# Attention scores in strict alternation, and a softmax denominator inverted over two chunks

## The chip, the cores and the metric

The kernel runs on one core of one Trainium2 chip. The metric is the device time of a whole execution in microseconds (us), the median of the runs of one kernel. The kernel before takes 3074.24 us (three runs, 3073.7 to 3077.11).

## The reference

One transformer layer (conditioned norm, attention, gated network) on two sequences of 2048 tokens with 512 features; its result is added to its input. Cut to what matters:

```python
def norm(x, t, gw, gb, bw, bb):          # conditioned RMS norm
    g = (t @ gw.T + gb)[:, None, :]; b = (t @ bw.T + bb)[:, None, :]
    return g * x * rsqrt(mean(x * x, -1) + 1e-6) + b

def attention(x, Wq, Wk, Wv, Wo):        # 16 heads of 32 features
    q, k, v = (x @ Wq.T), (x @ Wk.T), (x @ Wv.T)
    p = softmax(einsum('blhd,bmhd->bhlm', q, k) / sqrt(32))
    return einsum('bhlm,bmhd->blhd', p, v) @ Wo.T

x1 = x + attention(norm(x, t, g1..., b1...), Wq, Wk, Wv, Wo)
y  = x1 + (silu(h @ gate.T) * (h @ hid.T)) @ out.T      # h = norm(x1, t, g2..., b2...)
return x + y
```

The kernel keeps single precision by splitting operands into a high and a low part and multiplying three times.

## The kernel before

**Stages.** First the norm and the projections to queries, keys and values, stored in scratch memory; then attention; then the output projection with the gated network. The change touches attention alone, which lies between about 327 and 1904 us of the span.

**Attention's loop.** It has 32 chunks (`STAGES`; the last is `LAST` = 31). A chunk is 512 queries (`CH`) of a group of four heads (`HG`) against all 2048 keys. It is cut into 8 periods (`PERIODS`), each two tiles of 128 keys. In a period TensorE does:

- 8 "exp" score matmuls (`scores_T`, L1235), transposed scores, keys on partitions. Each writes one of three banks of `sT`; ScalarE turns it into `prob` with an exponential (L786). A matmul may start when the exponential that read its bank three matmuls earlier is done (`s_before`). The last one of a chunk is an exception: it takes bank 1 and so waits for the exponential two matmuls before it, the sixth of period 7.
- 8 "max" score matmuls (`scores`, L1246) for a later chunk, queries on partitions. Each writes one of four slots of `smax` (`MSLOTS`); VectorE reduces it to a row maximum (L958), which frees the slot. The maxima of chunk c+1 are finished in period 6 of chunk c (`negate`), transposed on TensorE at the start of period 7 (`transpose_max`, L1253), copied to `rows` (`copy_rows`, L973) and sent by a DMA on SyncE's queue (`send_rows`) into the row that makes the exponentials subtract the maximum.
- 8 matmuls with the values (`times_v`, L1264; each leaves two records in the trace), for the probabilities of the period before.

The table `ORDER` says in which turn the 16 score matmuls of a period stand on TensorE. Engines run their instructions in the order of the program, each waiting at its head for semaphores; nothing else orders the work.

**The denominator.** GpSimd adds the probabilities of each pair of key tiles (`add_half`, L391, two halves per period), and DMAs that accumulate (L400) gather the sums in `total`. In period 3 (`DEN_PERIOD`) of the next chunk TensorE sums them over partitions into an `smax` slot (`denominators`, L1275, after `times_v`). VectorE copies the slot to `den_sb` (`copy_den`, L980) and inverts it in four pieces (`invert`, L986), one at the end of each of periods 4 to 7. GpSimd multiplies the chunk's output by it at the end of that chunk (`normalize`, L407), SyncE stores it (`store_o`). `den_sb` has one buffer: `copy_den` waits for the normalisation before it (`o_ready`). ScalarE copies a chunk's output out of PSUM (`evacuate`, L758) after period 0 of the next chunk.

**The last chunk** has no maxima to compute. In the "max" turns of its periods 2 to 5 stand matmuls of the output projection of the first token block (`first_o`, L1354). VectorE first splits that block (`split_o`, L991 and L993).

Of the kernel before, what the change touches and what calls it, by code (L numbers as in the profile page):

```python
# [46 lines left out]
def layer(nc, xT, cT, wT, modT, mod_bias, woT, w_blocks, ones_in, ident_in, qk_scr, v_scr, o_scr,  # L47
# [20 lines left out]
    MSLOTS = 4  # L68
    SUMS = 3
    MOVED = PERIODS - 2  # L70
    ORDER = ("max", "exp", "max", "exp", "exp", "max", "exp", "max", "max", "max", "exp", "exp",
             "max", "exp", "max", "exp")
    QUARTER = MT // HG
    TILES = 4
    DEN_PERIOD = 3
# [18 lines left out]
    with ExitStack() as ctx:  # L94
# [209 lines left out]
        def left(c):  # L304
            return STAGES - 1 - c
# [25 lines left out]
        with nc.Block() as block:  # L331

            @block.gpsimd
            def _(pool):
# [59 lines left out]
                def move_sum(c, j):  # L394

                    pool.wait_ge(pair_added, 2 * (c * PERIODS + j + 1))
                    if j >= 4:
                        landed(c, j - 2)
                    pool.sem_inc(pair_settled, 1)
                    pool.dma_start(total[:, c % 2, j % 2, :, :],  # L400
                                   pair_sum[:, (c * MOVED + j - 2) % SUMS, :, :],
                                   accum_op=ALU.add).then_inc(total_in[j % 2], 16)
# [7 lines left out]
                def chunk(c):  # L410
                    for j in range(PERIODS):
                        add_half(c, j, 0)
                        if j > 2:
                            move_sum(c, j - 1)
                        elif j == 0 and c > 0:
                            move_sum(c - 1, PERIODS - 1)
                        add_half(c, j, 1)
                        if j == PERIODS - 1 and c > 0:
                            normalize(c - 1)

                for c in range(STAGES):
# [38 lines left out]
            def _(sp):  # L460
# [150 lines left out]
                def chunk(c):  # L611
                    if c > 0:
                        sp.wait_ge(sT_ready, c * EXPS)
                    if left(c) >= 3:
                        load_q(c + 3)
                    if c // CPB + 1 < STAGES // CPB:
                        load_k(c // CPB + 1, c % CPB)
                        if c % CPB == 0 and c > 0:
                            sp.wait_ge(pv_done, c * MT)
                        load_v(c // CPB + 1, c % CPB)  # L620
                    if left(c) >= 1:
                        send_rows(c + 1, max_item(c))
                    if c == LAST - 2:
                        for part_n in range(2):
                            sp.dma_start(wo_part[:, part_n, :, :].bitcast(F32),
                                         wo_scr[part_n].rearrange("p (k n) -> p k n", k=KT)
                                         ).then_inc(wo_in, 16)
                        load_o(0)
                    if c == LAST - 1:
                        load_y(0, 0)  # L630
                    if c > 0 and c < LAST:
                        store_o(c - 1)

                for c in range(CPB):
                    project_chunk(c)
# [233 lines left out]
            def _(dve):  # L869
# [158 lines left out]

                def last_chunk():

                    split_o(0)
                    dve.wait_ge(x_loaded[0], 16)
                    take_o(0, TAIL)
                    take_o(1, TAIL + 1)
                    copy_den(LAST - 1, TAIL + 2, (TAIL + 2) % MSLOTS)
                    for piece in range(QT):
                        invert(piece, TAIL + 2)
                    split_o(1)
                    take_o(2, TAIL + 3)
                    take_o(3, TAIL + 4)  # L1040
                    sum_squares(0)
                    invert_root(0)
                    scale_x1(0)

                def chunk(c):
                    item = first_item(c)
                    rest = left(c)
                    at = 0
                    for p in range(PERIODS):
                        if p == PERIODS - 1 and rest >= 1:  # L1050
                            copy_rows(c + 1, item + at, (item + at) % MSLOTS)
                            at += 1
                        for x in range(p * PER, (p + 1) * PER):
                            if x < REST and rest >= 1:
                                reduce(item + at, (item + at) % MSLOTS, EARLY + x)
                                at += 1
                                if x == REST - 1:
                                    negate(c + 1, item + at - 1)
                            elif x >= REST and rest >= 2:
                                reduce(item + at, (item + at) % MSLOTS, x - REST)  # L1060
                                at += 1
                        if p == DEN_PERIOD and c > 0:
                            copy_den(c - 1, item + at, (item + at) % MSLOTS)
                            den_at = item + at
                            at += 1
                        if p >= DEN_PERIOD + 1 and c > 0:
                            invert(p - DEN_PERIOD - 1, den_at)

                dve.sem_inc(smax_free, MSLOTS)
                for k in range(QKV):  # L1070
# [520 lines left out]
```

## Time and profile before

| | us |
|---|---|
| median of the runs (3073.7 to 3077.11) | 3074.24 |
| the profiled execution, its own time | 3065.7 |
| its span | 3063.9 |
| TensorE busy | 3008.4 (98%) |
| VectorE busy | 2037.8 (67%) |
| ScalarE busy | 1393.1 (45%) |
| GpSimd busy | 1647.0 (54%) |

The span is what the profiler's rows cover; the execution's own time is 1.8 us more. PE is TensorE's matmuls and PEld its weight loads (the two overlap), DVE is VectorE, ACT ScalarE, POOL GpSimd, SP SyncE. A busy share near 100% on PE does not say that its matmuls stand as closely as they can, since the records of neighbouring matmuls overlap: the start times have to be read. Times inside the span count from its start; this execution's attention has chunk 13's last period at 1003.63 us, and chunk 14's periods 0 and 1 at 1010.02 and 1015.85 us.

### The profile page before, as it was taken

To read this page: it belongs to the slowest core of one execution; us is meant where nothing else is said; L and a number is where in the kernel's file an instruction comes from. 1 tells how busy PE (TensorE), PEld (TensorE's weight loads), DVE (VectorE), ACT (ScalarE), POOL (GpSimd) and SP (SyncE) were. 2 spreads that over 40 slices of the span, in tenths; PEclk is the share of its full clock that TensorE was granted. 3 is DMA by queue.
4 is the path that set the end of the run, shared out by engine and by line. 5 is a ranking of instruction groups with operands and counts; after the bars stand their busy time and mean duration, and the time that the engine had idled before them with its cause. 6 is when DMAs were issued, how large, how long until landed. Compare 5 with 4: busy or idle time off the path is not lost.

```text
span 3063.9 us, 39260 instructions
## 1 busy us (share of the span) xinstructions
PE 3008.4 (98%) x14960; PEld 2027.3 (66%) x14960; DVE 2037.8 (67%) x2872; ACT 1393.1 (45%) x2504; POOL 1647.0 (54%) x840
## 2 busy tenths in 40 slices
PE   7999999999999999999999999999999999999999
PEld 5778655555555555555555554778888878888887
DVE  4557888888898888889898885743333376333233
ACT  3221567676666666667676665411111132111111
POOL 4300689898998989899898988111121010211110
PEclk9999999999999999999999999999999999999999
DMA  6874578887888888788888778300000231100001
GB/s 223 293 251 172 127 165 180 166 182 164 173 171 171 181 165 183 164 174 171 172 178 166 155 169 205 143 21 21 21 21 21 80 132 43 41 21 21 21 0 55
DMA packets 129282, 396.98 MB, mean 130 GB/s; under 512 B 12368, under 2 KB 29648, under 8 KB 100832
## 3 DMA queue, kind: packets, MB, share of 16 engines
q0 software_dynamic: 30336, 213.92, 33.7%
q1 hardware_dynamic: 98784, 180.91, 19.7%
q8 instruction: 100, 1.64, 0.2%
q14 instruction: 62, 0.51, 0.0%
HBM read 126.06 MB, written 67.11 MB: 63 GB/s over the span
## 4 chain that ended last, share of the span: by engine, by line
PE 90%; DVE 3%; ACT 2%; POOL 2%; issue 2%; DMA 1%; ACTq 0%; POOLq 0%; SPq 0%; DVEq 0%
PE p_bank L1433 22%; PE p2a_smax L1246 16%; PE p2a_sT L1235 15%; PE p2a_o_ps L1264 14%; PE p_bank L1451 11%; PE p_tile L1200 8%; PE p_bank L1396 2%; PE p2a_smax L1275 2%; ACT p2a_prob L786 1%; DMA p2a_total<-p2a_pair_sum 1%; POOL p2a_pair_sum L391 1%; POOL p2a_total L391 1%; DVE p_a L1109 0%; PE p2a_smax L1354 0%; PE p_ss L1187 0%
## 5 line engine op out<-in xcount | busy, mean ns | idle before, releaser
L958 DVE TENSOR_REDUCE p_part<-p2a_smax 128x1 f32<-128x512 f32 x2048 | 1247.6, 678 | 107.5 <-PE p2a_smax L1246 103.7
L786 ACT ACTIVATE p2a_prob<-p2a_sT 128x512 f32<-128x512 f32 x2048 | 1060.8, 602 | 477.2 <-PE p2a_sT L1235 452.7
L391 POOL TENSOR_TENSOR p2a_pair_sum<-p2a_prob 128x1024 f32<-128x1024 f32 x384 | 964.5, 2517 | 147.3 <-ACT p2a_prob L786 146.6
L1246 PE MATMUL p2a_smax<-p2a_kbuf,p2a_qbuf 96*128 96x512 f32 x2048 | 755.4, 411 | 1.9 <-DVE p_part L958 1.5
L1235 PE MATMUL p2a_sT<-p2a_qbuf,p2a_kbuf 97*128 97x512 f32 x2048 | 743.3, 404 | 11.1 <-ACT p2a_prob L786 11.0
L1246 PEld LDWEIGHTS p2a_smax<-p2a_kbuf,p2a_qbuf 96*128 96x128 f32 x2048 | 386.8, 189 | 272.3 <-DVE p_part L958 157.2
L1235 PEld LDWEIGHTS p2a_sT<-p2a_qbuf,p2a_kbuf 97*128 97x128 f32 x2048 | 387.2, 189 | 170.8 <-ACT p2a_prob L786 112.0
L1264 PE MATMUL p2a_o_ps<-p2a_prob,p2a_vbuf 128*32 128x512 f32 x4096 | 495.2, 601 | 0.0
L1106 DVE TENSOR_TENSOR p_act_sb<-p_bank,p_act_sb 128x512 f32<-128x512 f32 x128 | 88.4, 691 | 520.1 <-ACT p_act_sb L819 520.1
L391 POOL TENSOR_TENSOR p2a_total<-p2a_prob 128x1024 f32<-128x1024 f32 x128 | 330.4, 2823 | 173.2 <-ACT p2a_prob L786 173.1
L819 ACT ACTIVATE p_act_sb<-p_bank 128x512 f32<-128x512 f32 x128 | 76.5, 598 | 715.1 <-PE p_bank L1433 715.1
L1433 PE MATMUL p_bank<-p_h,p_hi_even 128*128 128x512 f32 x1024 | 319.6, 394 | 4.4 <-DVE p_h L1018 4.4
L1433 PE MATMUL p_bank<-p_h,p_hi_odd 128*128 128x512 f32 x1024 | 316.0, 390 | 0.0
L1264 PEld LDWEIGHTS p2a_o_ps<-p2a_prob,p2a_vbuf 128*32 128x32 f32 x4096 | 107.2, 109 | 218.0 <-issue 153.4
L1433 PEld LDWEIGHTS p_bank<-p_h,p_hi_even 128*128 128x128 f32 x1024 | 193.7, 189 | 47.4 <-issue 7.2
L1433 PEld LDWEIGHTS p_bank<-p_h,p_hi_odd 128*128 128x128 f32 x1024 | 192.2, 188 | 40.7 <-issue 1.0
L1433 PE MATMUL p_bank<-p_h,p_lo_even 128*128 128x512 f32 x512 | 200.2, 391 | 0.0
L1433 PE MATMUL p_bank<-p_h,p_lo_odd 128*128 128x512 f32 x512 | 199.2, 389 | 0.0
L1200 PE MATMUL p_tile<-p_h,p_w_part 128*128 128x512 f32 x768 | 186.6, 398 | 10.1 <-DVE p_h L911 10.1
L1109 DVE TENSOR_TENSOR p_a<-p_act_sb,p_a 128x512 fp32r<-128x512 f32 x128 | 129.0, 1008 | 92.9 <-ACT p_a L825 92.9
L438 POOL CAST p_hi_even<-p_gu_raw 128x2048 fp32r<-128x2048 f32 x6 | 11.4, 1898 | 324.9 <-PE p_bank L1451 324.9
L400 POOL DMA_DIRECT2D p2a_total<-p2a_pair_sum x192 | 177.7, 925 | 1.5 <-issue 1.5
(100 smaller groups left out, 2736.7 us busy)
## 6 DMA issues: line engine op xcount, KB each, us to landing
p2a_total<-p2a_pair_sum POOLq DMA_DIRECT2D x192, 1024.0 KB, 7.3
qk_scr<-p_out_qk SPq DMA_DIRECT2D x128, 256.0 KB, 3.1
p2a_kbuf<-qk_scr SPq DMA_DIRECT2D x96, 256.0 KB, 11.1
p2a_qbuf<-qk_scr SPq DMA_DIRECT2D x96, 256.0 KB, 5.1
p_gu_raw<-in_w_blocks SPq DMA_DIRECT2D x12, 1024.0 KB, 5.1
p_xc<-in_xT SPq DMA_DIRECT2D x8, 1024.0 KB, 8.3
v_scr<-p_out_v SPq DMA_DIRECT2D x32, 256.0 KB, 2.4
p2a_vbuf<-v_scr SPq DMA_DIRECT2D x32, 256.0 KB, 12.3
```

The costliest lines, as they stand in the source:

```text
L391: pool.tensor_tensor(out, prob[:, at, heads, :], prob[:, at + 1, heads, :], ALU.add).then_inc(pair_added, 1)
L400: pool.dma_start(total[:, c % 2, j % 2, :, :], pair_sum[:, (c * MOVED + j - 2) % SUMS, :, :], accum_op=ALU.add).then_inc(total_in[j % 2], 16)
L786: act.activation(prob[:, i % TILES, h, :], sT[:, s_bank(n), :], ACT.Exp, scale=SCALE).then_inc(exp_done, 1)
L958: dve.tensor_reduce(part[:, k // KC, k % KC:k % KC + 1], smax[:, slot, :], AX_X, ALU.max).then_inc(smax_free, 1)
L1106: dve.tensor_tensor(act_sb[:, pair, :], bank[:, 2 * pair + 1, :], act_sb[:, pair, :], ALU.mult).then_inc(gu_free, 1)
L1109: dve.tensor_tensor(a[:, pair, 1, :], act_sb[:, pair, :], a[:, pair, 0, :].bitcast(F32), ALU.subtract).then_inc(a_ready, 1)
L1200: mm = pe.matmul(tile[:, bank, :], lhs, rhs, start=(kt == 0 and n == 0), stop=(kt == KT - 1 and n == 2))
L1235: pe.matmul(sT[:, s_bank(n), :], kbuf[c // CPB % 2][:, h, i * P:(i + 1) * P], qbuf[c % 4][:, h, :], start=True, stop=True).then_inc(sT_rea ...
L1246: pe.matmul(smax[:, slot, :], qbuf[c % 4][0:ROWS, h, q * P:(q + 1) * P], kbuf[c // CPB % 2][0:ROWS, h, kc * CH:(kc + 1) * CH], start=True, ...
L1264: mm = pe.matmul(o_ps[cols, :], vbuf[c // CPB % 2][:, i, cols], prob[:, i % TILES, h, :], start=(i == 0), stop=(i == MT - 1))
L1433: mm = pe.matmul(bank[:, 2 * (t % 2) + which, :], wp[w][stat][:, gate_up(w, which, kt, ht)], hc[:, mov, kt, :], start=(n == 0), stop=(n == ...
L1451: mm = pe.matmul(bank[:, 4 + f, :], wp[w][stat][:, down(ht, f)], a[:, t % 2, mov, :], start=(ht == 0 and n == 0), stop=(ht == HT - 1 and n ...
```

## The change

The table becomes exp, max, exp, max through the period. The four pieces of the inverted denominator of chunk c - 1, which stood at periods 4 to 7 of chunk c, stand at period 5 of chunk c (piece 0) and at periods 0, 1 and 2 of chunk c + 1 (pieces 1 to 3). `normalize` moves from the end of the next chunk to behind period 2's additions of the chunk after it, and `store_o` from behind the loads and the row transfer to in front of the row transfer, a chunk later. The last chunk normalises the one before it at its end, as before.

```diff
-    ORDER = ("max", "exp", "max", "exp", "exp", "max", "exp", "max", "max", "max", "exp", "exp",
-             "max", "exp", "max", "exp")
+    ORDER = ("exp", "max") * 8
@@ GpSimd, chunk(c)
+                        if j == DEN_PERIOD - 1 and c > 1:
+                            normalize(c - 2)
                         add_half(c, j, 1)
-                        if j == PERIODS - 1 and c > 0:
+                        if j == PERIODS - 1 and c == LAST:
                             normalize(c - 1)
@@ SyncE, chunk(c)
+                    if c > 1:
+                        store_o(c - 2)
                     if left(c) >= 1:
                         send_rows(c + 1, max_item(c))
...
-                    if c > 0 and c < LAST:
-                        store_o(c - 1)
@@ VectorE, last_chunk()
+                    for piece in range(1, QT):
+                        invert(piece, None)
                     split_o(0)
@@ VectorE, chunk(c)
-                        if p >= DEN_PERIOD + 1 and c > 0:
-                            invert(p - DEN_PERIOD - 1, den_at)
+                        if p < DEN_PERIOD and c > 1:
+                            invert(p + 1, None)
+                        if p == DEN_PERIOD + 2 and c > 0:
+                            invert(0, den_at)
```

TensorE, period 7 of a chunk in the kernel before: L1264 the values, L1253 the transposed maxima, L1235 exp matmuls, L1246 max matmuls.

```order
L1264 MATMUL p2a_o_ps<-p2a_prob,p2a_vbuf 32x512 x8
L1253 MATMUL p2a_smax<-p_ident,p_negmax 16x128
L1246 MATMUL p2a_smax<-p2a_kbuf,p2a_qbuf 128x512
L1235 MATMUL p2a_sT<-p2a_qbuf,p2a_kbuf 128x512
L1246 MATMUL p2a_smax<-p2a_kbuf,p2a_qbuf 128x512
L1235 MATMUL p2a_sT<-p2a_qbuf,p2a_kbuf 128x512 x2
L1246 MATMUL p2a_smax<-p2a_kbuf,p2a_qbuf 128x512
L1235 MATMUL p2a_sT<-p2a_qbuf,p2a_kbuf 128x512
L1246 MATMUL p2a_smax<-p2a_kbuf,p2a_qbuf 128x512 x3
L1235 MATMUL p2a_sT<-p2a_qbuf,p2a_kbuf 128x512 x2
```

The same place in the changed kernel, whose lines stand five lower (L1269, L1258, L1240, L1251).

```order
L1269 MATMUL p2a_o_ps<-p2a_prob,p2a_vbuf 32x512 x8
L1258 MATMUL p2a_smax<-p_ident,p_negmax 16x128
L1240 MATMUL p2a_sT<-p2a_qbuf,p2a_kbuf 128x512
L1251 MATMUL p2a_smax<-p2a_kbuf,p2a_qbuf 128x512
L1240 MATMUL p2a_sT<-p2a_qbuf,p2a_kbuf 128x512
```

An exp matmul is now the first of the 16 and a max matmul the last; before it was the other way round, with two exp and three max matmuls in a row in between. The same 16 matmuls stand in every period.

VectorE, from one chunk's row copy (L973) to the next one's in the kernel before: L958 the maxima's reductions, L986 the pieces of the reciprocal, L980 the copied denominator, L964 the negated maxima.

```order
L973 COPY p2a_rows<-p2a_smax 16x128
L958 TENSOR_REDUCE p_part<-p2a_smax 128x1 x8
L986 RECIPROCAL p2a_den_sb<-p2a_den_sb 128x128
L958 TENSOR_REDUCE p_part<-p2a_smax 128x1 x32
L980 COPY p2a_den_sb<-p2a_smax 128x512
L958 TENSOR_REDUCE p_part<-p2a_smax 128x1 x8
L986 RECIPROCAL p2a_den_sb<-p2a_den_sb 128x128
L958 TENSOR_REDUCE p_part<-p2a_smax 128x1 x8
L986 RECIPROCAL p2a_den_sb<-p2a_den_sb 128x128
L958 TENSOR_REDUCE p_part<-p2a_smax 128x1 x4
L964 TENSOR_REDUCE p_negmax<-p_part 128x16
```

The same stretch in the changed kernel (L974, L959, L987, L981, L965).

```order
L974 COPY p2a_rows<-p2a_smax 16x128
L959 TENSOR_REDUCE p_part<-p2a_smax 128x1 x16
L987 RECIPROCAL p2a_den_sb<-p2a_den_sb 128x128
L959 TENSOR_REDUCE p_part<-p2a_smax 128x1 x8
L987 RECIPROCAL p2a_den_sb<-p2a_den_sb 128x128
L959 TENSOR_REDUCE p_part<-p2a_smax 128x1 x8
L987 RECIPROCAL p2a_den_sb<-p2a_den_sb 128x128
L959 TENSOR_REDUCE p_part<-p2a_smax 128x1 x8
L981 COPY p2a_den_sb<-p2a_smax 128x512
L959 TENSOR_REDUCE p_part<-p2a_smax 128x1 x16
L987 RECIPROCAL p2a_den_sb<-p2a_den_sb 128x128
L959 TENSOR_REDUCE p_part<-p2a_smax 128x1 x4
```

No reciprocal stands next to the row copy any more, nor in period 6, where the maxima are negated; three stand in periods 0 to 2.

## Rows read from the trace of the kernel before

**Rows 1.** The page: busy shares, and the granted clock in 40 slices.
```profile
PE 3008.4 (98%) x14960; PEld 2027.3 (66%) x14960; DVE 2037.8 (67%) x2872; ACT 1393.1 (45%) x2504; POOL 1647.0 (54%) x840
...
PEclk9999999999999999999999999999999999999999
```

**Rows 2.** Windows: chunk 14 from period 1 on, chunks 30 and 31 likewise; us, busy, clock, DMA.
```profile
1015.80:1064.70 48.90, 48.69 (x277) 26.62 (x273) 43.22 (x71) 33.75 (x65) 44.36 (x24) 1.00 0.82 173
1798.50:1848.70 50.20, 48.91 (x258) 23.34 (x254) 42.91 (x53) 33.43 (x65) 45.38 (x24) 0.97 0.85 197
1848.70:1903.70 55.00, 51.69 (x269) 25.99 (x265) 17.37 (x15) 33.33 (x60) 46.29 (x23) 0.97 0.76 185
```

**Rows 3.** Timeline of PE, period 1 of chunk 14: start us, us, what.
```profile
1015.85 0.50 PE L1246 MATMUL p2a_smax<-p2a_kbuf,p2a_qbuf 96*128 96x512 f32 x1
1016.18 0.40 PE L1235 MATMUL p2a_sT<-p2a_qbuf,p2a_kbuf 97*128 97x512 f32 x1
...
1019.23 0.39 PE L1246 MATMUL p2a_smax<-p2a_kbuf,p2a_qbuf 96*128 96x512 f32 x1
1019.46 0.42 PE L1235 MATMUL p2a_sT<-p2a_qbuf,p2a_kbuf 97*128 97x512 f32 x1
1019.81 1.92 PE L1264 MATMUL p2a_o_ps<-p2a_prob,p2a_vbuf 128*32 128x512 f32 x16
1021.67 0.50 PE L1246 MATMUL p2a_smax<-p2a_kbuf,p2a_qbuf 96*128 96x512 f32 x1
```

**Rows 4.** Timeline of PE, period 7 of chunk 13 and the next period's start.
```profile
1003.63 0.28 PE L1253 MATMUL p2a_smax<-p_ident,p_negmax 128*16 128x128 f32 x1
1003.66 0.48 PE L1246 MATMUL p2a_smax<-p2a_kbuf,p2a_qbuf 96*128 96x512 f32 x1
...
1007.74 0.49 PE L1235 MATMUL p2a_sT<-p2a_qbuf,p2a_kbuf 97*128 97x512 f32 x1 [0.21 <-ACT p2a_prob L786]
1008.16 1.92 PE L1264 MATMUL p2a_o_ps<-p2a_prob,p2a_vbuf 128*32 128x512 f32 x16
1010.02 0.50 PE L1246 MATMUL p2a_smax<-p2a_kbuf,p2a_qbuf 96*128 96x512 f32 x1
```

**Rows 5.** Timeline of PEld: the weight loads of those two last exp matmuls.
```profile
1019.38 0.19 PEld L1235 LDWEIGHTS p2a_sT<-p2a_qbuf,p2a_kbuf 97*128 97x128 f32 x1 [0.19 <-ACT p2a_prob L786]
1007.74 0.19 PEld L1235 LDWEIGHTS p2a_sT<-p2a_qbuf,p2a_kbuf 97*128 97x128 f32 x1 [0.52 <-ACT p2a_prob L786]
```

**Rows 6.** Timeline of ACT: period 7's fifth and sixth exponential, the evacuation before period 1's.
```profile
1006.60 1.08 ACT L786 ACTIVATE p2a_prob<-p2a_sT 128x512 f32<-128x512 f32 x2
1015.98 0.60 ACT L758 ACTIVATE p2a_o_sb<-p2a_o_ps 128x512 f32<-128x512 f32 x1 [1.01 <-PE p2a_o_ps L1264]
1016.62 1.09 ACT L786 ACTIVATE p2a_prob<-p2a_sT 128x512 f32<-128x512 f32 x2
```

**Rows 7.** Waits of the whole execution: us in total, times, longest.
```profile
PEld p2a_sT L1235 <- ACT p2a_prob L786: 112.0, 493, 2.1
```

**Rows 8.** Timeline of DVE around period 7 of chunk 13, and the copied denominator.
```profile
1003.52 0.94 DVE L986 RECIPROCAL p2a_den_sb<-p2a_den_sb 128x128 f32<-128x128 f32 x1
1004.52 4.85 DVE L958 TENSOR_REDUCE p_part<-p2a_smax 128x1 f32<-128x512 f32 x8
1035.23 0.69 DVE L980 COPY p2a_den_sb<-p2a_smax 128x512 f32<-128x512 f32 x1 [2.33 <-PE p2a_smax L1275]
```

**Rows 9.** Timeline of POOL, additions of periods 2 and 3 of chunk 14.
```profile
1026.69 4.75 POOL L391 TENSOR_TENSOR p2a_pair_sum<-p2a_prob 128x1024 f32<-128x1024 f32 x2 [0.64 <-ACT p2a_prob L786]
1032.52 2.37 POOL L391 TENSOR_TENSOR p2a_pair_sum<-p2a_prob 128x1024 f32<-128x1024 f32 x1 [1.07 <-ACT p2a_prob L786]
```

**Rows 10.** Groups by line: the normalisation; timeline of DVE, the first block's split.
```profile
L407 POOL TENSOR_TENSOR p2a_o_sb<-p2a_o_sb,p2a_den_sb 128x512 f32<-128x512 f32 x32 | 49.6, 1549 | 17.6 <-DVE p2a_den_sb L986 17.6
1838.52 11.42 DVE L993 TENSOR_TENSOR p_h<-p_o_raw,p_h 128x2048 fp32r<-128x2048 f32 x1
1873.90 1.16 DVE L991 CAST p_h<-p_o_raw 128x2048 fp32r<-128x2048 f32 x1
```

## The prediction

> **What bounds the kernel now.** I read the page first: TensorE is busy 98% of the span at nearly the full granted clock [rows 1]. The windows then show the same inside attention: an ordinary chunk takes 48.9 us and PE is busy 48.69 of them, while VectorE has 43.2, ScalarE 33.8 and GpSimd 44.4 us of work [rows 2]. So only two things can change the time: how closely TensorE's matmuls stand, and whether another engine begins to hold them up. For that I read start times in PE's timeline.
>
> An ordinary period is 5.82 us (1015.85 to 1021.67) [rows 3]. The first matmul is followed after 0.33 us, the next fourteen steps up to 1019.46 take 3.28, so 0.234 each, then 0.35 to the values at 1019.81, and 1.86 for these. Period 7 of a chunk is 6.39 us (1003.63 to 1010.02) [rows 4], 0.57 more, and there PE stands still for ScalarE: the last exp matmul starts at 1007.74, where its place at 0.234 a step would be 1003.66 + 0.33 + 14 x 0.234 = 1007.27. Its weight load waited 0.52 us [rows 5].
>
> What it waits for follows from the dependence: as the last of its chunk it needs the period's sixth exponential. The fifth starts at 1006.60, two take 1.08 and one takes 0.60, so the sixth starts at 1007.08 [rows 6]; 0.65 later the weight load starts. The same distance stands in the ordinary case in both timelines: exponentials are 0.49 apart when they wait for nothing (1.09 - 0.60), and the last exp matmul's load, at 1019.38 [rows 5], is 0.15 behind the start of the matmul ahead (1019.23) and costs almost nothing: its matmul still starts at its place and only lasts 0.42 in place of 0.39. A load up to 0.15 late is therefore nearly free. The waits view counts 493 such waits of exp weight loads, 112 us, that mostly cost PE nothing [rows 7].
>
> **Part 1, the order, in period 7.** No matmul is added or removed. The transposition takes 0.03 as now. The first exp matmul then starts at 0.03 and, as the period's first matmul, lasts 0.50 like the ones at 1015.85 and 1021.67 [rows 3]; its exponential starts 0.04 after its end (1016.18 + 0.40 to 1016.62 [rows 3, 6]), so at 0.57. The sixth starts 5 x 0.49 = 2.45 later if every exp matmul is in time. They are: these come at 0.47 a pair, faster than exponentials run, and none stands late as the fifth did behind three max matmuls in a row. So 3.02, plus 0.65, gives 3.67 for the last exp matmul. Its place by the steps is 0.03 + 0.33 + 13 x 0.234 = 3.40, so it waits 0.27. The last max matmul follows after 0.23, at 3.90. The values start 0.07 before the end of the matmul ahead of them in both rows (1019.46 + 0.42 against 1019.81; 1007.74 + 0.49 against 1008.16), and a matmul in time lasts 0.40: 0.33 later, 4.23. With 1.86 for the values the period is 6.09 us against 6.39. That is 0.30 a chunk. Chunks 0 to 29 have such a period 7: 9.0 us. Bounds: 0.10 a chunk (3 us) if the late fifth exponential is not what makes it long, 0.57 (17 us) if the whole wait goes.
>
> A rule of the Trainium skill bears on this ("TensorE: Matmul & The Clock Gate", in its first table and under "The mechanism" of row and column tiling): TensorE's queue can pull a weight load ahead of matmuls in flight, while matmuls keep their order. The rows agree: loads start with the matmul ahead. If it also pulled the last max matmul's load past the waiting exp load, the sum would gain at most some 0.1 a chunk more; no row shows a load passing another.
>
> **Part 2, the order, in ordinary periods.** Exponentials start at 0.54 in place of 0.77, since the exp matmul is first. The fifth starts at 0.54 + 4 x 0.49 = 2.50, which lets the last exp load start at 3.15; its place is one step before its matmul's 0.33 + 13 x 0.234 = 3.37, so 3.14. It is in time, and by the rule of 0.15 has as much in hand. Now a max matmul, in time, is the period's last: it starts at 3.61 as the last one does now, and the values follow 0.33 later instead of 0.35. The period is 5.80. With 6 such periods in 30 chunks that is 180 x 0.02 = 3.6 us. Bounds: nothing, and 0.05 a period, 9 us, if the extra 0.01 at places in the steps go too.
>
> The max side: a reduction now starts at about 0.33 + 0.40 + 0.04 = 0.77 in place of 0.53, and they run 0.60 apart (4.85 for 8) [rows 8]. The last max matmul needs the fourth, which ends at 0.77 + 1.80 + 0.68 = 3.25; its load's place is 3.38. Enough.
>
> **Part 3, period 1.** ScalarE evacuates the previous chunk's output at its start: at 1015.98, and the exponential follows at 1016.62, 0.64 later [rows 6]. Today the exponential could not start earlier anyway; now it could, at 0.54, and the evacuation holds it to between 0.62 (0.13 + 0.49) and 0.77. At the worst the last exp load comes at 0.77 + 1.96 + 0.65 = 3.38, 0.24 late, of which 0.15 is free. Cost 0 to 0.09, taken as 0.05: 30 x 0.05 = 1.5 us lost.
>
> **Part 4, the reciprocals.** Four pieces of 0.94 [rows 8] a chunk, as before. Next to the row copy one goes: at 1003.52 it holds the reductions of period 7 to 1004.52, 0.89 into the period in place of 0.53. What late reductions cost there is inside the 0.30 of part 1. In periods 0 to 2 VectorE has 4.8 + 0.94 = 5.74 of 5.80 us: it fits, and 0.13 remains at the reductions' deadline. The copied denominator (1035.23, 0.69) [rows 8] holds reductions to about 0.8 in period 4, where they now start at 0.77 anyway. Counted as nothing; if the cover in periods 0 to 2 fails, each 0.1 us over costs 0.1 x 3 x 30 = 9 us.
>
> The Trainium skill has a rule against this part ("SBUF — State Buffer", section "Who interferes with whom"): VectorE and GpSimd share a port pair that one instruction holds to its end, and a VectorE operation with two SBUF inputs or a two-port mode is among those that take it. The trace has its like for two inputs: the split at 1838.52 lasted 11.42 us [rows 10]. A reciprocal has one input and lasted 0.94 beside GpSimd's additions, so it doesn't take the pair here, and by this the sum stays.
>
> **Part 5, normalisation and store.** GpSimd's normalisation is 1.55 us [rows 10]. Moved behind period 2's additions, which end at 1026.69 + 4.75 = 1031.44 [rows 9], it ends at 32.99, so the next addition starts 0.5 later than 1032.52; GpSimd has 1.07 idle there. The new danger is its follower: the copied denominator now waits for it, at 1035.23, so 2.2 us remain; behind that copy stand the reductions of period 4, and TensorE waits for them. SyncE's store now waits until then ahead of the row transfer of period 7, far later; the loads in front of it go out about 6 us earlier. In the last chunk SyncE is held behind this store to about 1867, so the load of the second output block goes out there in place of 1850; it is needed at 1873.90 [rows 10], which may slip some us without a matmul behind it. Nothing counted; chunk 30's and 31's periods without max matmuls keep their order.
>
> **The sum.** 9.0 + 3.6 - 1.5 = 11.1 us. I take off 1 for the slack that is nearly zero in parts 2 and 4, so 10. The profiled execution took 3065.7 of its own time, so 3055.7. The median of the runs is 8.5 above the profiled one: 3074.2 - 10 = 3064.2 us.
>
> **Rivals.**
>
> - ScalarE's pace takes the place of the wait. The exp matmuls come every 0.47, exponentials every 0.49, and in part 2 nothing was left over but 0.15. If the last exp matmul is held 0.05 in each of the 180 periods, 9 of the 11 us go: about 3072. For it: the last load is already 0.15 late in ordinary periods. Against: exponentials start 0.23 earlier while the last exp matmul also moves by 0.24, so this distance is what it is today. 20%.
> - The closer spacing gives more: the bounds of parts 1 and 2 half reached, some 10 us more, 3054. 10%.
> - Slower: the copied denominator waits for the normalisation. It decides from the point where GpSimd runs 2.2 us later in period 2 than in rows 9. Then VectorE holds period 4's reductions; 1 us beyond that point is 30 us over the chunks: 3064 + 30 = 3094. For it: GpSimd's work is 44.4 of 48.9 us. Against: the normalisation no longer stands before period 0, where it put the additions behind, and GpSimd idles before period 2's. 5%.
> - Slower: the reciprocals hit the reductions' deadline in periods 0 to 2 or are held by GpSimd, 0.2 us over each time: 18 us lost, 3082. VectorE is nearly full there, but gets that period back. 5%.
>
> **How the numbers follow.** The forecast (gain 6 to 15 us) has 60%, its own range is 3059 to 3068. 0.2% is 6 us, about what a measurement can tell from no change. Faster: 60 + 10 = 70% with 2 off for the edge, 68%. Same: 23%. Slower: 9%. The range of 8 in 10 takes in the larger gain and ScalarE's pace: 3053 to 3074 us.
>
> **What the profile after would show.** Period 7 near 6.1 us, with the last exp matmul waiting about 0.27 for ScalarE and a max matmul behind it; ordinary periods 5.80; period 1 up to 5.87; an ordinary chunk 48.55 in place of 48.9. The copied denominator still at the end of TensorE's sum over partitions (not of GpSimd's normalisation), and reciprocals of 0.94. It would be wrong if ordinary periods came out above 5.82, with exp loads more than 0.15 behind the matmul ahead, or if period 4 grew.

## The result and the profile after

The changed kernel takes 3049.88 us (median of six runs, 3049.23 to 3052.44); the kernel before took 3073.97 in the same comparison (six runs, 3067.02 to 3077.11). The ratio is 0.993 with a 95% interval of 0.9918 to 0.9942: 18 to 25 us faster. The forecast was a gain of 10 us, to 3064.2, with a range of 3053 to 3074: the direction was right, the gain is more than twice the forecast one, and the time lies outside the range.

The profiled executions tell a different story from the medians. The span went from 3063.9 to 3048.3 us, so 15.6 us, not 24. That mismatch is the first thing to explain; the second is why 15.6 and not 10.

The page after, same rows as [rows 1]:

```profile
PE 2996.8 (98%) x14960; PEld 2052.2 (67%) x14960; DVE 2047.2 (67%) x2872; ACT 1365.2 (45%) x2504; POOL 1647.2 (54%) x840
...
PEclk9999999999999999999999999999999999999999
```

Nothing in it says where the time went: TensorE is at 98% as before, with 11.6 us less busy. Start times do. PE's timeline after, period 1 of chunk 14, to be held against [rows 3] (L1240 exp, L1251 max, L1269 the values):

```profile
1008.99 0.50 PE L1240 MATMUL p2a_sT<-p2a_qbuf,p2a_kbuf 97*128 97x512 f32 x1
1009.33 0.40 PE L1251 MATMUL p2a_smax<-p2a_kbuf,p2a_qbuf 96*128 96x512 f32 x1
...
1012.62 0.39 PE L1251 MATMUL p2a_smax<-p2a_kbuf,p2a_qbuf 96*128 96x512 f32 x1
1012.95 1.92 PE L1269 MATMUL p2a_o_ps<-p2a_prob,p2a_vbuf 128*32 128x512 f32 x16
1014.80 0.50 PE L1240 MATMUL p2a_sT<-p2a_qbuf,p2a_kbuf 97*128 97x512 f32 x1
```

The period is 5.81 us, the last matmul is a max one and the values follow it after 0.33. Period 7 of chunk 13, against [rows 4]:

```profile
997.05 0.28 PE L1258 MATMUL p2a_smax<-p_ident,p_negmax 128*16 128x128 f32 x1
997.08 0.48 PE L1240 MATMUL p2a_sT<-p2a_qbuf,p2a_kbuf 97*128 97x512 f32 x1
...
1000.20 0.39 PE L1251 MATMUL p2a_smax<-p2a_kbuf,p2a_qbuf 96*128 96x512 f32 x1
1000.69 0.50 PE L1240 MATMUL p2a_sT<-p2a_qbuf,p2a_kbuf 97*128 97x512 f32 x1
1001.03 0.40 PE L1251 MATMUL p2a_smax<-p2a_kbuf,p2a_qbuf 96*128 96x512 f32 x1
1001.36 1.92 PE L1269 MATMUL p2a_o_ps<-p2a_prob,p2a_vbuf 128*32 128x512 f32 x16
1003.22 0.50 PE L1240 MATMUL p2a_sT<-p2a_qbuf,p2a_kbuf 97*128 97x512 f32 x1
```

The last exp matmul starts 0.49 after the max matmul ahead in place of 0.23, a wait of 0.26 us, and the period is 6.17 us. By the starts of all periods of chunks 1 to 29, means in us (the gains are taken before rounding):

| period | before | after | gain |
|---|---|---|---|
| 0 | 5.82 | 5.78 | 0.04 |
| 1 | 5.82 | 5.81 | 0.02 |
| 2 | 5.82 | 5.80 | 0.03 |
| 3 (with the denominators) | 7.54 | 7.51 | 0.03 |
| 4 | 5.86 | 5.79 | 0.07 |
| 5, 6 | 5.82 | 5.79 | 0.03 each |
| 7 | 6.40 | 6.17 | 0.24 |
| chunk | 48.92 | 48.43 | 0.49 |

Over 29 chunks that is 14.1 of the 15.6 us. Another 0.5 was gained before chunk 1 starts and 1.1 behind attention; chunks 30 and 31 together were the same.

The windows after, chunk 14 from its period 1 on, against the first of [rows 2]:

```profile
1015.20:1063.64 48.44, 48.34 (x275) 27.44 (x274) 43.65 (x72) 32.80 (x65) 44.39 (x24) 1.00 0.83 175
```

VectorE and GpSimd have the same work as before in a shorter chunk, and PE is busy for 48.34 of its 48.44 us.

### The profile page after: what moved, and what is told of

The parts are those of the page before. It is cut to its first block, busy times and chain, and to the rows that moved or that the text cites. A ratio compares the mean times of both kernels' runs of the same rounds, so it can differ in the third digit from the quotient of the medians.

```text
span 3048.3 us, 39260 instructions
## 1 busy us (share of the span) xinstructions
PE 2996.8 (98%) x14960; PEld 2052.2 (67%) x14960; DVE 2047.2 (67%) x2872; ACT 1365.2 (45%) x2504; POOL 1647.2 (54%) x840
## 4 chain that ended last, share of the span: by engine, by line
PE 91%; ACT 4%; DVE 3%; issue 1%; DMA 0%; SPq 0%; ACTq 0%; DVEq 0%
PE p_bank L1438 22%; PE p2a_sT L1240 16%; PE p2a_o_ps L1269 16%; PE p2a_smax L1251 14%; PE p_bank L1456 11%; PE p_tile L1205 8%; ACT p2a_prob L787 3%; PE p2a_smax L1280 2%; PE p_bank L1401 2%; DVE p_a L1114 0%; PE p2a_smax L1359 0%; PE p_ss L1192 0%; DVE p_x_rms L1005 0%; DVE p_sq L879 0%; PE p_bank L1424 0%
## 5 line engine op out<-in xcount | busy, mean ns | idle before, releaser
L959 DVE TENSOR_REDUCE p_part<-p2a_smax 128x1 f32<-128x512 f32 x2048 | 1251.4, 682 | 85.6 <-PE p2a_smax L1251 74.4
L787 ACT ACTIVATE p2a_prob<-p2a_sT 128x512 f32<-128x512 f32 x2048 | 1035.9, 624 | 479.5 <-PE p2a_sT L1240 475.3
L1240 PE MATMUL p2a_sT<-p2a_qbuf,p2a_kbuf 97*128 97x512 f32 x2048 | 843.5, 413 | 7.0 <-ACT p2a_prob L787 4.0
L1251 PE MATMUL p2a_smax<-p2a_kbuf,p2a_qbuf 96*128 96x512 f32 x2048 | 806.0, 396 | 1.7 <-DVE p_part L959 1.3
L1240 PEld LDWEIGHTS p2a_sT<-p2a_qbuf,p2a_kbuf 97*128 97x128 f32 x2048 | 388.8, 190 | 299.9 <-issue 188.6
L1269 PE MATMUL p2a_o_ps<-p2a_prob,p2a_vbuf 128*32 128x512 f32 x4096 | 496.2, 602 | 0.0
L1251 PEld LDWEIGHTS p2a_smax<-p2a_kbuf,p2a_qbuf 96*128 96x128 f32 x2048 | 390.6, 191 | 78.0 <-DVE p_part L959 3.1
L390 POOL TENSOR_TENSOR p2a_total<-p2a_prob 128x1024 f32<-128x1024 f32 x128 | 313.3, 2457 | 191.6 <-ACT p2a_prob L787 191.6
L1269 PEld LDWEIGHTS p2a_o_ps<-p2a_prob,p2a_vbuf 128*32 128x32 f32 x4096 | 107.2, 109 | 246.2 <-ACT p2a_prob L787 166.3
L439 POOL CAST p_hi_even<-p_gu_raw 128x2048 fp32r<-128x2048 f32 x6 | 11.4, 1897 | 324.6 <-PE p_bank L1456 324.6
L1205 PEld LDWEIGHTS p_tile<-p_h,p_w_part 128*128 128x128 f32 x768 | 145.2, 189 | 44.0 <-issue 13.6
```

The source lines that it names most:

```text
L390: pool.tensor_tensor(out, prob[:, at, heads, :], prob[:, at + 1, heads, :], ALU.add).then_inc(pair_added, 1)
L787: act.activation(prob[:, i % TILES, h, :], sT[:, s_bank(n), :], ACT.Exp, scale=SCALE).then_inc(exp_done, 1)
L959: dve.tensor_reduce(part[:, k // KC, k % KC:k % KC + 1], smax[:, slot, :], AX_X, ALU.max).then_inc(smax_free, 1)
L1205: mm = pe.matmul(tile[:, bank, :], lhs, rhs, start=(kt == 0 and n == 0), stop=(kt == KT - 1 and n == 2))
L1240: pe.matmul(sT[:, s_bank(n), :], kbuf[c // CPB % 2][:, h, i * P:(i + 1) * P], qbuf[c % 4][:, h, :], start=True, stop=True).then_inc(sT_rea ...
L1251: pe.matmul(smax[:, slot, :], qbuf[c % 4][0:ROWS, h, q * P:(q + 1) * P], kbuf[c // CPB % 2][0:ROWS, h, kc * CH:(kc + 1) * CH], start=True, ...
```

## The experiments

**Is the longer median a gait of its own?** The runs of the kernel before lie in two groups. Over all comparisons of this study its code ran 91 times: 40 runs at 3063.9 to 3069.5 us (median 3066.7) and 51 at 3071.8 to 3082.8 (median 3074.0), none in between. The text calls them the two gaits; their medians are 7.3 us apart. A copy without any edit was profiled again.

> The kernel before, unchanged. Its six runs so far lie in two groups, 3067 to 3069 us and 3074 to 3077 us; its profiled run took 3065.7. Theory A (the kernel before has two gaits, and its late exp weight loads make it fall into the longer one): the runs of this copy again spread over more than 5 us, and if its profile is of the longer group, ordinary periods or period 7 are longer in it than 5.82 and 6.39 us, by some 8 us over attention. Rival B (the spread comes from outside attention, from the start or from the granted clock): attention takes 1576 us in its profile whatever its time is. Rival C (chance of that chip): the runs lie within 3 us.

Median 3070.34 us, 3063.94 to 3074.91, six of twelve runs in the upper group. Its profile was of the lower one (span 3063.8), with the periods of [rows 3, 4] and chunks of 48.90. Rival C falls. Whether A or B holds this could not say, since the long gait was not in the profile.

**The order alone.**

```diff
-    ORDER = ("max", "exp", "max", "exp", "exp", "max", ...)
+    ORDER = ("exp", "max") * 8
```

> The changed order of the score matmuls alone; reciprocals, normalisation and store stay where they were. Theory A (the order is what gains): period 7 is 6.15 to 6.25 us with its last exp matmul waiting about 0.25, other ordinary periods 5.79, a chunk 48.4 to 48.6, and the time is 3050 to 3053 us with little spread. Rival B (the spread reciprocals are needed for it): periods 4 to 7 stay long, since a reduction now starts 0.24 later in the period and a reciprocal follows it, a chunk is 48.7 or more and the time 3057 to 3062 us.

The median is 3057.59 us (ratio 0.9958, 0.9943 to 0.9973), but the runs are in two groups again: 3049.8 and 3050.8, and four at 3057.1 to 3058.8. The profile, of the lower group, has a chunk of 48.43, period 7 at 6.16 and period 4 at 5.79: all of the changed kernel's gain inside the chunks. So the order alone makes the shorter chunks, and it leaves the second gait, about 8 us, where it was.

**The rest alone**: the changed kernel with the old `ORDER` put back, so spread reciprocals, later normalisation and later store.

> The old order; reciprocals over two chunks, normalisation and store later, as in the changed kernel. Theory A (the order is what gains): period 7 is about 6.32 us, as in chunk 0 of the kernel before, which has no reciprocals, period 4 stays 5.86, the rest 5.82, a chunk 48.85, and the time is 2 to 3 us under the kernel before, with the same spread. Rival B (the normalisation before period 0 or the reciprocals hold the exponentials back): periods 0 and 1 shrink too and the gain is over 8 us.

3063.83 us, eleven runs from 3062.4 to 3065.9 (ratio 0.9981, 0.9972 to 0.999), and none in an upper group. The chunk is 48.86: period 7 fell from 6.40 to 6.33 and nothing else. That agrees with A but for the spread, which A said would stay. So with the old order this part of the change is worth 2 to 3 us (1.7 in the chunks, 2.9 between the medians of this kernel and of the lower group) and, on top, removes the second gait.

**The other strict order.**

```diff
-    ORDER = ("exp", "max") * 8
+    ORDER = ("max", "exp") * 8
```

> The changed kernel with its table turned round: max, exp, max, exp through the period, so strict turns, but the exp matmul is the last of each pair. Theory A (the first matmul of a period being an exp one, and a max one being the last, is half of it; the even spacing the other half): the last exp matmul of period 7 stands at place 16, starts 0.24 later than in the changed kernel, and the values follow 0.42 behind it: period 7 about 6.17 to 6.2, ordinary periods 5.80 to 5.82; 3051 to 3055 us. Rival B (even spacing is all): the same time as the changed kernel, 3050 us, within 1 us. Rival C (only exp first matters): back to 5.82 and 6.3, 3058 us or more.

3052.98 us (3051.5 to 3055.9). Ordinary periods are 5.79 and period 7 is 6.15, as with exp first; only period 4 stays at 5.86, since the maxima's first reduction there again stands behind the copied denominator. What shortens the periods is the even spacing, not which kind comes last: here an exp matmul is the last, in time, and the values follow it after 0.32 as they follow a max one in the changed kernel. Exp first adds the 0.07 of period 4, about 2 us (the spans are 1.4 apart, the medians 3.1).

**The last exp matmul at the last place.** The forecast's main step was that period 7 is long for one reason, the wait for the sixth exponential.

```diff
+    ORDER_LAST = ("exp", "max") * 7 + ("max", "exp")
...
-                        for step in ORDER:
+                        for step in (ORDER_LAST if p == PERIODS - 1 else ORDER):
```

> The changed kernel, but in period 7 of every chunk the last two score matmuls change places: max, then exp. Theory A (period 7 is long only because the last exp matmul waits for the sixth exponential, which is not ready at place 15): the matmul now has place 16, waits at most 0.05 us, and period 7 falls from 6.17 to about 6.03 us, since the values follow 0.42 behind it in place of 0.23 + 0.33; 29 x 0.13 = 4 us off, 3046 us. Rival B (the wait only moves, since a max matmul waits at its place): the same time as the changed kernel, 3050 us.

3044.59 us (3042.6 to 3045.2; ratio 0.9914, 0.9898 to 0.9931 to the kernel before): a version faster than both. PE's timeline of its period 7, last three steps and the next period (L1252 max, L1241 exp):

```profile
997.16 0.66 PE L1252 MATMUL p2a_smax<-p2a_kbuf,p2a_qbuf 96*128 96x512 f32 x2
997.65 0.49 PE L1241 MATMUL p2a_sT<-p2a_qbuf,p2a_kbuf 97*128 97x512 f32 x1
998.07 1.92 PE L1270 MATMUL p2a_o_ps<-p2a_prob,p2a_vbuf 128*32 128x512 f32 x16
999.93 0.50 PE L1241 MATMUL p2a_sT<-p2a_qbuf,p2a_kbuf 97*128 97x512 f32 x1
```

The exp matmul starts 0.26 after the second of the two max ones, so it waits 0.04 at most, and the period is 5.93, less than the 6.03 expected. The values follow 0.42 behind it, as in [rows 4]. The exp matmul starts 3.65 us into the period, in the changed kernel 3.64: ScalarE is no faster. What is saved is the max matmul behind it, 0.34 + 0.33 in place of 0.42.

**What is the second gait?** The forecast had passed by a row: VectorE's subtraction in the split of the first output block, 11.42 us long [rows 10] where the same one for the second block takes 2.29. It has two inputs in SBUF, and GpSimd is at work all that time. In the profile of the kernel before it ended at 1849.94, and TensorE's first output matmul came at 1854.19, 4 us later: no cost. A run in which it lasts longer pays. The first attempt moved the one normalisation that lies in that stretch.

```diff
+                        if j == DEN_PERIOD - 1 and c == LAST:
+                            normalize(c - 2)
-                        if j == PERIODS - 1 and c > 0:
+                        if j == PERIODS - 1 and c > 0 and c != LAST - 1:
                             normalize(c - 1)
```

> The kernel before with one thing changed, once: chunk 29's normalisation on GpSimd stands behind period 2's additions of the last chunk, not at the end of chunk 30. Theory A (the second gait of the kernel before is one stall at one place: VectorE's split of the first output block, 11.42 us long in the profile, waits until GpSimd has a gap between instructions; that gap is 0.1 us wide there, and a run that misses it waits until about 1860 us, 8 us later than TensorE's first output matmul): with the gap widened by the 1.55 us of the normalisation all runs lie at 3062 to 3067 us, and the split ends before 1849. Rival B (the second gait is spread over all the chunks, by the reciprocals or the normalisation at each chunk's end): the runs still lie in two groups, at 3065 and 3073 us.

The remedy failed: 3067.47 us, runs from 3063.6 to 3072.8, four of twelve above 3071. But here the profiled execution was itself one of the long ones (3071.55 us), and it shows the mechanism. VectorE's timeline has the subtraction:

```profile
1838.64 20.38 DVE L995 TENSOR_TENSOR p_h<-p_o_raw,p_h 128x2048 fp32r<-128x2048 f32 x1
```

PE's timeline of the same run (L1237 exp, L1266 the values, L1356 the output matmuls):

```profile
1850.80 1.92 PE L1266 MATMUL p2a_o_ps<-p2a_prob,p2a_vbuf 128*32 128x512 f32 x16
1859.12 0.77 PE L1356 MATMUL p2a_smax<-p_h,p_wo_part 128*128 128x512 f32 x1 [6.40 <-issue]
1859.68 0.63 PE L1237 MATMUL p2a_sT<-p2a_qbuf,p2a_kbuf 97*128 97x512 f32 x1
1860.11 1.05 PE L1356 MATMUL p2a_smax<-p_h,p_wo_part 128*128 128x512 f32 x2
```

The subtraction starts at the usual moment and lasts 20.38 us, to 1859.02. TensorE's output matmul stands at the head of its queue and starts 0.1 later; PE was idle for 6.40 us. Behind it eight steps from one matmul to the next take 0.41 to 0.56 us in place of 0.23 (the first of a period 0.34). The windows of the same trace give TensorE's granted clock there (the third number from the right, a share of full speed):

```profile
1845.00:1852.00 7.00, 6.69 (x37) 2.29 (x41) 7.00 (x1) 5.79 (x12) 7.00 (x5) 1.00 1.05 218
1859.00:1861.00 2.00, 1.88 (x5) 1.52 (x6) 0.02 (x1) 0.60 (x1) 0.00 (x0) 0.50 0.00 0
...
1864.00:1866.00 2.00, 2.00 (x11) 1.12 (x14) 0.51 (x1) 1.75 (x4) 0.00 (x0) 1.00 0.03 8
```

Before the idle stretch it is at the upper of its two levels (2.4 GHz), behind it at the lower (1.2), and later at the upper again. The eight steps take 3.5 us in place of 2.0. So 6.4 of idling and 1.5 of slow matmuls make the 8 us. (This execution's span is only 5.8 longer than that of [rows 1]: it comes to the stall 1.5 us earlier, its values matmuls at 1850.80 against 1852.34.) Neither A nor B of the first experiment was right: the stall lies inside attention, but at one place. A long run of the unedited kernel was never profiled; that its upper group is this stall follows from this profile and from the later edits that remove it. GpSimd in the same stretch:

```profile
1838.75 4.71 POOL L391 TENSOR_TENSOR p2a_pair_sum<-p2a_prob 128x1024 f32<-128x1024 f32 x2
1843.40 0.89 POOL L400 DMA_DIRECT2D p2a_total<-p2a_pair_sum  x1
1844.01 2.69 POOL L391 TENSOR_TENSOR p2a_pair_sum<-p2a_prob 128x1024 f32<-128x1024 f32 x1
1846.35 2.67 POOL L391 TENSOR_TENSOR p2a_total<-p2a_prob 128x1024 f32<-128x1024 f32 x1
1848.77 1.10 POOL L400 DMA_DIRECT2D p2a_total<-p2a_pair_sum  x1
1849.38 7.48 POOL L391 TENSOR_TENSOR p2a_total<-p2a_prob 128x1024 f32<-128x1024 f32 x3
```

Its additions follow one another without a gap until 1856.9, and VectorE finishes 2.2 us after that, about the subtraction's own length. GpSimd's timeline in the profile of the kernel before shows the same:

```profile
1838.62 4.68 POOL L391 TENSOR_TENSOR p2a_pair_sum<-p2a_prob 128x1024 f32<-128x1024 f32 x2
...
1846.18 1.59 POOL L407 TENSOR_TENSOR p2a_o_sb<-p2a_o_sb,p2a_den_sb 128x512 f32<-128x512 f32 x1
1847.88 4.29 POOL L391 TENSOR_TENSOR p2a_total<-p2a_prob 128x1024 f32<-128x1024 f32 x1
```

The normalisation ends at 1847.77, the subtraction 2.2 later at 1849.94, and the addition behind it takes 4.29 in place of 2.4: now GpSimd is the one that waits. So the two take turns. Who starts first by the records does not decide it: both subtractions start 0.1 us before an addition (1838.52 against 1838.62 here) and wait for it all the same.

In the mirror experiment the normalisation was put back into the changed kernel:

```diff
-                        if j == DEN_PERIOD - 1 and c > 1:
+                        if j == DEN_PERIOD - 1 and 1 < c < LAST:
                             normalize(c - 2)
-                        if j == PERIODS - 1 and c == LAST:
+                        if j == PERIODS - 1 and c >= LAST - 1:
                             normalize(c - 1)
```

> The changed kernel with chunk 29's normalisation back at the end of chunk 30, all others where the changed kernel has them. Theory A (the one stall): some or all runs rise by about 8 us, to 3057 to 3060. Rival B (spread over the chunks): no run rises; 3050 us as the changed kernel.

3049.55 us, all five runs between 3049.0 and 3051.5. Moving the normalisation neither removes the second gait nor brings it back. The same was tried by length:

```diff
+                    pieces = 8 if c == LAST - 2 else 1
+                    for k in range(pieces):
+                        cols = slice(k * CH // pieces, (k + 1) * CH // pieces)
```

> The kernel before with chunk 29's normalisation, alone, in eight instructions of 64 columns, so that GpSimd is longer at work at the end of chunk 30 and has no gap before the last chunk's additions. Theory A (the one stall): all runs are in the slower group, about 3073 us or above, and the profile shows it: the split lasts 18 us or more and TensorE stands still about 8 us before its first output matmul. Rival B: two groups as before, and the split about 11 us long.

3065.43 us (3064.4 to 3070.4), against the expectation of a longer wait: no run in the upper group, though two of twelve, at 3070.0 and 3070.4, lie between the two. The subtraction lasted 10.23 us in the profile, to 1848.50, and the first two small instructions, begun at 1845.99 and 1846.27, lasted 2.7 each where the others take 0.55. So it got in ahead of the first of them, where in the profile of [rows 1] it had lost to the whole normalisation. Why is open; that the number of boundaries matters is not shown.

What did differ between the kernels with and without a second gait is when the subtraction comes: with spread reciprocals, three pieces stand in front of the split. So that was moved alone.

```diff
-                        if p >= DEN_PERIOD + 1 and c > 0:
+                        if p >= DEN_PERIOD + 1 and c > 0 and (c < LAST - 1 or p == DEN_PERIOD + 1):
                             invert(p - DEN_PERIOD - 1, den_at)
...
+                    for piece in range(1, QT):
+                        invert(piece, None)
                     split_o(0)
```

> The kernel before, with one change at one place: pieces 1 to 3 of chunk 29's reciprocal stand behind chunk 30's row copy, in front of VectorE's split of the first output block, not in chunk 30's periods 5 to 7. That starts the split's subtraction about 2 us later, near 1841 us, as in the kernel with the old order and spread reciprocals, where it was over in 4.35 us. Theory A (the second gait is this subtraction waiting for GpSimd; whether it waits long hangs on the moment at which it comes): all runs lie at 3062 to 3067 us, the subtraction lasts under 6 us. Rival B (the second gait comes from the reciprocals or the normalisations of the other 29 chunks): two groups again, at 3065 and 3073 us. Rival C (the moment doesn't matter, it is chance): two groups, and the subtraction long in some.

Twelve runs from 3064.9 to 3069.0 us, none in the upper group, where 7 of the 17 runs of the kernel before on that chip were. In all seven profiles with a late split the subtraction takes 4.3 us (shown are this experiment, the old order with spread reciprocals, the changed kernel):

```profile
1841.73 4.35 DVE L993 TENSOR_TENSOR p_h<-p_o_raw,p_h 128x2048 fp32r<-128x2048 f32 x1
```

```profile
1841.22 4.35 DVE L995 TENSOR_TENSOR p_h<-p_o_raw,p_h 128x2048 fp32r<-128x2048 f32 x1
```

```profile
1826.06 4.33 DVE L994 TENSOR_TENSOR p_h<-p_o_raw,p_h 128x2048 fp32r<-128x2048 f32 x1
```

In these seven the cast ahead of it, which takes 1.16 when alone [rows 10], takes 2.6 to 2.8, and GpSimd's two additions beside it take 6.0 in place of 4.7: the cast gets in between the two, and the subtraction right behind the second. In all six profiles with an early split the subtraction starts 0.1 us before an addition, at the end of a DMA issue, and takes 6.95 to 20.38. Why it loses there is not shown.

The reverse edit in the changed kernel puts the split in front of the three pieces.

```diff
-                    for piece in range(1, QT):
-                        invert(piece, None)
                     split_o(0)
+                    for piece in range(1, QT):
+                        invert(piece, None)
```

> The changed kernel with the split of the first output block in front of the three reciprocal pieces of the last chunk, not behind them: its subtraction starts about 2.7 us earlier. All else as in the changed kernel. Theory A (the moment of the subtraction decides): the runs lie in two groups, 3050 and 3057 to 3059 us, or all in the slower one, and the profile shows a subtraction of over 7 us. Rival B (spread over the chunks): all runs at 3050 us, as the changed kernel.

Half of A: the subtraction is long again,

```profile
1823.05 10.19 DVE L994 TENSOR_TENSOR p_h<-p_o_raw,p_h 128x2048 fp32r<-128x2048 f32 x1
```

but it was over in time in all six runs (3049.8 to 3053.5). An early split makes the long wait; whether it goes past the first output matmul, 17.7 us behind the subtraction's start here, is not settled by its place on VectorE alone. In this profile GpSimd stands idle for 1.4 us from 1831.1, for a DMA, and the subtraction's last 2.2 us begin there. The order alone also has an early split, and four of its six runs were long: so the rest of the change may protect an early split as well, which no run here isolates.

Last, the order with the one-place edit of the later split, all other reciprocals, normalisations and stores as before.

> The changed order, and of all the rest only the one-place change of the run before: pieces 1 to 3 of chunk 29's reciprocal stand in front of the split of the first output block; the other chunks' reciprocals, all normalisations and stores stay where the kernel before has them. Theory A (the gain is the order plus the one avoided stall): all runs lie at 3049 to 3053 us like the changed kernel, none at 3057 to 3059 as four of six of the order alone. Rival B (the other reciprocals and normalisations matter): some runs at 3057 or above.

3050.54 us, six runs from 3049.0 to 3051.8 (ratio 0.9931, 0.9918 to 0.9943): the changed kernel's time, from two of its edits. Rival B falls: the other reciprocals and the normalisations are not needed for it.

## Why the prediction was right or wrong

**The step that failed: the last line of the sum.** The forecast took the gain from the profiled execution and subtracted it from the median, as if the 8.5 us between the two were an offset that stays. They were the difference between two gaits of the kernel before; the change removes the slower. The three runs then known (3073.7 to 3077.11) all lay in the upper group, so only the profiled execution stood apart. Of the 24 us measured, 15.6 are in the profiles and about 8 are the stall of the first output block. The forecast had its row [rows 10], used it only as an example of a port held by another engine, and did not ask what happens in a run where the wait lasts longer. That the direction was right is not luck: 15.6 us of the gain stand in the profiles.

The Trainium skill ("SBUF — State Buffer", section "Who interferes with whom") says that a VectorE instruction with two SBUF inputs and a GpSimd instruction that reads SBUF exclude each other, and that issue order decides who waits. The trace agrees with the first half: the same subtraction took 4.3, 7, 10, 11 and 20 us, in each case until a GpSimd instruction had ended and 2.2 more. With the second it agrees only in part. The second block's subtraction, begun 0.3 us before an addition while GpSimd was idle, took its 2.29 and the addition 4.29; the first block's, begun 0.1 before one, waited, and not for one instruction but for up to seven.

**Part 1, period 7: right mechanism, 0.24 in place of 0.30.** The wait of 0.27 was measured as 0.26. The period came out at 6.17 and not 6.09; the missing 0.08 is behind the wait: the last max matmul starts 0.34 after the waiting exp one and not 0.23, because its weight load starts 0.11 behind the other's:

```profile
1000.69 0.19 PEld L1240 LDWEIGHTS p2a_sT<-p2a_qbuf,p2a_kbuf 97*128 97x128 f32 x1 [0.53 <-ACT p2a_prob L787]
1000.80 0.19 PEld L1251 LDWEIGHTS p2a_smax<-p2a_kbuf,p2a_qbuf 96*128 96x128 f32 x1
```

No load passed a waiting one, though that of the max matmul had nothing to wait for (the reduction that frees its slot ended at 1000.3). Of what the prediction took from the Trainium skill ("TensorE: Matmul & The Clock Gate", first table) the trace shows loads ahead of matmuls, and none ahead of a load. That the wait for the sixth exponential is what makes the period long is shown by the exp matmul at the last place: period 7 fell to 5.93.

**Part 2, ordinary periods: 0.03 in place of 0.02**, within its bounds. Nearly all of it is the last step, 0.35 before and 0.32 after by the means of chunks 1 to 29 (the forecast had 0.33). That the last matmul is now a max one is not the reason, as the max-first order shows: what matters is that its load is in time.

**Part 3, period 1: no loss, a gain of 0.02.** ScalarE's timeline has the exponential only 0.50 behind the evacuation, the lower end of the bounds:

```profile
1009.13 0.60 ACT L759 ACTIVATE p2a_o_sb<-p2a_o_ps 128x512 f32<-128x512 f32 x1 [1.35 <-PE p2a_o_ps L1269]
1009.63 0.59 ACT L787 ACTIVATE p2a_prob<-p2a_sT 128x512 f32<-128x512 f32 x1
```

So the 0.64 of [rows 6] was the exponential's own start, not the evacuation's price.

**Part 4: the copied denominator in period 4** was counted as nothing and gave 0.04 on top of the 0.03 of an ordinary period. The text had seen that reductions now start at the time to which the copy holds them, and had not turned this into the 0.04 by which period 4 was longer than its neighbours. The max-first order, which keeps 5.86 there, shows it. The reciprocals in periods 0 to 2 cost nothing, as said; taken from next to the row copy they give 0.07 in period 7 with the old order. With the new order nothing is left of this: 6.16 with the reciprocal there, 6.17 without.

**Part 5: right in its result.** The forecast put the normalisation behind period 2's two additions, with 2.2 us to spare; the edit puts it between them. In chunk 14 it ends at 1023.07 and the copied denominator starts at 1028.31, when TensorE's sum ends, so 5.2 us were to spare. The 1 us taken off for thin slack was not needed.

**The sum per chunk** was 0.37 and is 0.49, times 29 or 30. With that alone the time would have been within the range. The rival that the closer spacing gives more was the nearest to what happened in the chunks; neither slower rival came.

## What to carry to other kernels

When the median lies well above the profiled execution, look at the single runs first: two groups with nothing between them can be a race, and a change can take a whole group away. Here the race showed in the profile as an instruction several times longer than its like, over 4 us before it was needed.

Where a matmul stream feeds two engines, try even alternation first: here it cost nothing and took 0.03 us off every ordinary period. The one matmul with a nearer dependence belonged at the last place: a wait of 0.26 us with another matmul behind it cost 0.37.

## What the runs showed of the hardware

- A VectorE subtraction with two SBUF inputs beside a stream of GpSimd additions took 2.3 us when it began while GpSimd was idle and 4.3, 7.0, 10.2, 11.4 or 20.4 beside them, at one place in nearly the same code. GpSimd could keep VectorE out over seven additions and two DMA issues in a row, though the subtraction began 0.1 us before the first of them. Why it got in at a particular boundary is open.
- The matmul behind one that had waited 0.26 us started 0.34 us after it, in place of 0.23.
- Behind 6.4 us without a matmul the granted clock was 0.50, and eight steps in a row took 0.44 us on average in place of 0.25.
